# A transformer layer on eight cores: another order of arrival for x tiles and value weights in the first stage

**Profiler page.** How to read it: one execution, slowest core, us unless ns; L and a number is a source line. 1 busy time by engine, 2 the same in 40 slices (tenths; PEclk the granted TensorE clock), 3 DMA queues, 4 the chain that set the end, 5 groups by cost and what they waited for, 6 DMA issues and landing times.

```text
span 2103.2 us, 27666 instructions; the slowest of 8 cores (2083.7 to 2103.2 us)
## 1 busy us (share of the span) xinstructions
PE 2028.5 (96%) x10293; PEld 1010.5 (48%) x10480; DVE 1084.7 (52%) x1361; ACT 439.2 (21%) x672; POOL 216.9 (10%) x412
## 2 busy tenths in 40 slices
PE   3999999999999988799999999999999999999999
PEld 2545565656565533344444444444444444444444
DVE  4532656565656636667777777777777401010101
ACT  2331343433333310012222222222222000000000
POOL 1000000000000120111111121121121100000000
PEclk9999999999999999899999999999999999999999
DMA  9423777696766797748776666666566767465651
GB/s 228 154 59 61 106 119 107 101 127 103 108 103 106 138 125 162 126 99 151 150 143 92 87 84 90 87 84 94 84 87 90 157 127 154 80 147 90 131 101 60
DMA packets 244963, 236.81 MB, mean 113 GB/s; under 512 B 176608, under 2 KB 176736, under 8 KB 241760
## 3 DMA queue, kind: packets, MB, share of 16 engines
q0 software_dynamic: 58752, 142.63, 44.7%
q1 hardware_dynamic: 186080, 92.40, 20.4%
HBM read 306.28 MB, written 20.97 MB: 156 GB/s over the span
## 4 chain that ended last, share of the span: by engine, by line
PE 93%; DMA 5%; DVE 1%; issue 1%; SPq 0%; POOL 0%; ACT 0%; DVEq 0%; POOLq 0%; ACTq 0%
PE psA L575 20%; PE psW L411 10%; PE psA L613 10%; PE psB L575 10%; PE psW L423 5%; PE psW L401 5%; PE psW L613 5%; PE psB L613 5%; PE psW L575 5%; PE psA L373 3%; PE psW L462 3%; PE psA L444 2%; DMA xt<-xkv 2%; PE psB L373 2%; PE psA L539 1%; PE psW L539 1%
## 5 line engine op out<-in xcount | busy, mean ns | idle before, releaser
L575 PE MATMUL psA<-h,s 128*128 128x512 bf16 x973 | 232.7, 379 | 1.0
L411 PE MATMUL psW<-h,wk 128*128 128x512 bf16 x1007 | 229.1, 379 | 0.9
L575 PE MATMUL psA<-h,a 128*128 128x512 bf16 x971 | 222.8, 379 | 2.2 <-DVE h L871 0.8
L575 PE MATMUL psB<-t,a 128*128 128x512 bf16 x973 | 222.9, 379 | 1.0
L886 DVE TENSOR_TENSOR osb<-psA,x2r 128x512 f32<-128x512 f32 x16 | 11.1, 692 | 396.6 <-PE psA L613 396.6
L613 PE MATMUL psA<-wd,hidden 128*128 128x512 bf16 x753 | 190.7, 379 | 0.8
L411 PEld LDWEIGHTS psW<-h,wk 128*128 128x128 bf16 x1024 | 100.2, 98 | 117.4
L575 PEld LDWEIGHTS psA<-h,a 128*128 128x128 bf16 x992 | 96.9, 98 | 118.6 <-issue 2.1
L946 ACT ACTIVATE p<-psA,stats 128x1280 bf16<-128x1280 f32 (+1 forms) x64 | 105.4, 1648 | 229.3 <-DVE stats L707 229.3
L575 PEld LDWEIGHTS psA<-h,s 128*128 128x128 bf16 x992 | 97.1, 98 | 117.0
L575 PEld LDWEIGHTS psB<-t,a 128*128 128x128 bf16 x992 | 97.1, 98 | 117.0
(11 more groups left out here) (131 smaller groups left out, 2377.5 us busy)
## 6 DMA issues: line engine op xcount, KB each, us to landing
wd<-wd_t POOLq DMA_DIRECT2D x64, 512.0 KB, 5.2
a<-wg_t POOLq DMA_DIRECT2D x124, 256.0 KB, 6.8
a<-wu_t POOLq DMA_DIRECT2D x124, 256.0 KB, 7.3
xt<-xkv SPq DMA_DIRECT2D x16, 1024.0 KB, 6.4
wq<-wq_t POOLq DMA_DIRECT2D x16, 512.0 KB, 7.9
wk<-wk_t POOLq DMA_DIRECT2D x16, 512.0 KB, 7.7
xr<-xkv POOLq DMA_DIRECT2D x16, 512.0 KB, 6.4
x2r<-x2s SPq DMA_DIRECT2D x32, 256.0 KB, 7.1
```

What stands on the lines that cost most here:

```text
L411: mm = pe.matmul(bank(k, b), sb["wk"][:, cc, :], h1[:, cc, c * 512:(c + 1) * 512], start=(cc == 0), stop=(cc == NKT - 1))
L575: mm = pe.matmul(bank(k, b), left[:, c, :], right[:, c, :], start=(c == 0), stop=(c == 7))
```

**Starting point.**

| | us |
|---|---|
| time, median of 3 runs | 2148.01 |
| lowest and highest of the 3 | 2103.28, 2446.27 |
| time of the profiled execution | 2104.77 |
| span of its slowest core (all cores: 2083.7 to 2103.2) | 2103.2 |
| TensorE busy | 2028.5 (96%) |
| VectorE busy | 1084.7 (52%) |
| ScalarE busy | 439.2 (21%) |
| chain that ended last, share of TensorE | 93% |
| the same, share of DMA | 5% |

**Task.**

```python
x = x + attention(layernorm(x), wq, wk, wv, wo)     # 4 x 2048 x 2048, 16 heads of 128, causal softmax
x = x + (silu(h @ w_gate.T) * (h @ w_up.T)) @ w_down.T   # h = layernorm(x), hidden width 8192
```

**Patch.** The x tiles have five buffers in place of three. Tile 0 comes in SyncE's queue; tiles 1 and 2 come in GpSimd's queue, between the first and the second half (256 columns each) of the group 0 value weights; tiles 3 to 15 follow in SyncE's queue once tile 1 has landed. The group 1 weights are loaded after the eleventh norm. VectorE does statistics and norm of tiles 0 to 2 one after the other, and from tile 3 on the statistics run one tile ahead of the norm. Transposes use four banks of PSUM (4 to 7) in place of two; value tiles use banks 0 to 3. TensorE computes group 0 of tiles 0 to 2 in halves of 256 columns, then one transpose and one group 0 tile in turn, and all 16 tiles of group 1 at the end. One logarithm on a constant is run by ScalarE at the start. The fifth x buffer and the normalized tiles lie in parts of `v` that are not yet written.

```diff
@@ -56,8 +56,10 @@
     "xt0":    (X0 + 32768, [128, D], F32),
     "xt1":    (X0 + 40960, [128, D], F32),
     "xt2":    (X0 + 49152, [128, D], F32),
-    "htm0":   (X0 + 57344, [128, D], BF16),
-    "htm1":   (X0 + 61440, [128, D], BF16),
+    "xt3":    (X0 + 57344, [128, D], F32),
+    "xt4":    (V0 + 57344, [128, D], F32),
+    "htm0":   (V0 + 49152, [128, D], BF16),
+    "htm1":   (V0 + 53248, [128, D], BF16),
 
     "wv0":    (X0, [128, NKT, 256], BF16),
     "wv1":    (X0 + 8192, [128, NKT, 256], BF16),
...
@@ -243,7 +246,8 @@
 
         k.d_eye = sem("d_eye")
         k.d_msk = sem("d_msk")
-        k.d_x = sems("d_x", 3)
+        k.d_x = sems("d_x", 5)
+        k.d_xs = sems("d_xs", 2)
         k.d_wva = sems("d_wva", 8)
         k.d_wq = sem("d_wq")
         k.d_wk = sem("d_wk")
...
@@ -349,41 +354,58 @@
     h1 = sb["h1"]
     v = sb["v"]
 
-    def turn(n, groups):
-        for g in groups:
+    def turn(n):
+        for g in range(4):
             at = 4 * n + g
             if g == 0:
                 pe.wait_ge(k.v_norm, n + 1)
-            if at >= 2:
-                pe.wait_ge(k.a_t, at - 1)
+            if at >= 4:
+                pe.wait_ge(k.a_t, at - 3)
             for i in range(4):
                 c = 4 * g + i
-                mm = pe.matmul(bank(k, 6 + g % 2, i * 128, (i + 1) * 128),
+                mm = pe.matmul(bank(k, 4 + g, i * 128, (i + 1) * 128),
                                sb["htm%d" % (n % 2)][:, c * 128:(c + 1) * 128], eye[:, :],
                                start=True, stop=True)
             mm.then_inc(k.p_t, 1)
 
+    def v_pair(t, p):
+
+        if p == 0:
+            pe.wait_ge(k.a_t, 4 * t + 4)
+        for c in range(NKT):
+            if t == 0 and c % 8 == 0:
+                pe.wait_ge(k.d_wva[2 * p + c // 8], 16)
+            mm = pe.matmul(bank(k, t, 256 * p, 256 * p + 256), h1[:, c, t * 128:(t + 1) * 128],
+                           sb["wva0"][:, c, 256 * p:256 * p + 256], start=(c == 0), stop=(c == NKT - 1))
+        if p == 1:
+            mm.then_inc(k.p_va[0], 1)
+
     def v_tile(t, g):
         pe.wait_ge(k.a_t, 4 * t + 4)
-        if t >= 3:
-            pe.wait_ge(k.a_va if g == 0 else k.v_va, t - 2)
+        if t >= 4:
+            pe.wait_ge(k.a_va if g == 0 else k.v_va, t - 3)
+        elif g == 1:
+            pe.wait_ge(k.a_va, 13 + t)
         for c in range(NKT):
-            if t == 0 and c % 4 == 0:
-                pe.wait_ge(k.d_wva[4 * g + c // 4], 16)
-            mm = pe.matmul(bank(k, 3 * g + t % 3), h1[:, c, t * 128:(t + 1) * 128],
+            if g == 1 and t == 0 and c % 4 == 0:
+                pe.wait_ge(k.d_wva[4 + c // 4], 16)
+            mm = pe.matmul(bank(k, t % 4), h1[:, c, t * 128:(t + 1) * 128],
                            sb["wva%d" % g][:, c, :], start=(c == 0), stop=(c == NKT - 1))
         mm.then_inc(k.p_va[g], 1)
 
     pe.wait_ge(k.d_eye, 16)
-    for n in range(NKT):
-        turn(n, (0, 1))
-        if n >= 1:
-            v_tile(n - 1, 0)
-        turn(n, (2, 3))
-        if n >= 4:
-            v_tile(n - 4, 1)
+    for n in range(3):
+        turn(n)
+        v_pair(n, 0)
+    v_pair(0, 1)
+    v_pair(1, 1)
+    turn(3)
+    v_pair(2, 1)
+    for n in range(4, NKT):
+        turn(n)
+        v_tile(n - 1, 0)
     v_tile(15, 0)
-    for t in range(12, 16):
+    for t in range(NKT):
         v_tile(t, 1)
 
     def work_bank(n):
@@ -661,32 +683,36 @@
         dve.bn_aggr(col(C_MV + 2 * (n % 2), 2), col(C_ST + 24 * (n % 2), 24)).then_inc(k.v_st, 1)
 
     def stats(n):
-        dve.wait_ge(k.d_x[n % 3], 16 * (n // 3 + 1))
+        if n in (1, 2):
+            dve.wait_ge(k.d_xs[n - 1], 16)
+        else:
+            dve.wait_ge(k.d_x[n % 5], 16 * (n // 5 + (0 if n % 5 in (1, 2) else 1)))
         for q in range(4):
             dve.bn_stats(col(C_ST + 24 * (n % 2) + 6 * q, 6),
-                         sb["xt%d" % (n % 3)][:, q * 512:(q + 1) * 512]).then_inc(k.v_st, 1)
+                         sb["xt%d" % (n % 5)][:, q * 512:(q + 1) * 512]).then_inc(k.v_st, 1)
         aggregate(n)
 
     def norm(n):
         dve.wait_ge(k.a_rs, n + 1)
         if n >= 2:
             dve.wait_ge(k.p_t, 4 * (n - 1))
-        dve.tensor_scalar(sb["htm%d" % (n % 2)][:, :], sb["xt%d" % (n % 3)][:, :],
+        dve.tensor_scalar(sb["htm%d" % (n % 2)][:, :], sb["xt%d" % (n % 5)][:, :],
                           col(C_MV + 2 * (n % 2)), col(C_RS + n % 2),
                           AOP.subtract, AOP.mult).then_inc(k.v_norm, 1)
 
     def v_tile_copy(t):
         dve.wait_ge(k.p_va[1], t + 1)
-        dve.tensor_copy(sb["v"][:, 4:8, t * 128:(t + 1) * 128], bank(k, 3 + t % 3)).then_inc(k.v_va, 1)
-
-    for n in range(NKT):
+        dve.tensor_copy(sb["v"][:, 4:8, t * 128:(t + 1) * 128], bank(k, t % 4)).then_inc(k.v_va, 1)
+
+    for n in range(3):
         stats(n)
-        if n >= 1:
-            norm(n - 1)
-        if n >= 6:
-            v_tile_copy(n - 6)
-    norm(15)
-    for t in range(10, 16):
+        norm(n)
+    stats(3)
+    for n in range(3, NKT):
+        if n + 1 < NKT:
+            stats(n + 1)
+        norm(n)
+    for t in range(NKT):
         v_tile_copy(t)
 
     def k_copy(h, c):
@@ -903,22 +929,27 @@
     def turn_copies(n):
         for g in range(4):
             act.wait_ge(k.p_t, 4 * n + g + 1)
-            act.copy(sb["h1"][:, 4 * g:4 * g + 4, n * 128:(n + 1) * 128], bank(k, 6 + g % 2)).then_inc(k.a_t, 1)
+            act.copy(sb["h1"][:, 4 * g:4 * g + 4, n * 128:(n + 1) * 128], bank(k, 4 + g)).then_inc(k.a_t, 1)
 
     def v_tile_copy(t):
         act.wait_ge(k.p_va[0], t + 1)
-        act.copy(sb["v"][:, 0:4, t * 128:(t + 1) * 128], bank(k, t % 3)).then_inc(k.a_va, 1)
+        act.copy(sb["v"][:, 0:4, t * 128:(t + 1) * 128], bank(k, t % 4)).then_inc(k.a_va, 1)
 
     act.wait_ge(k.v_eps, 1)
-    for n in range(NKT):
+    act.activation(col(C_WARM), col(C_EPS), AF.Ln).then_inc(k.a_warm, 1)
+    for n in range(3):
         deviation(n)
-        if n >= 1:
-            turn_copies(n - 1)
-        if n >= 3:
-            v_tile_copy(n - 3)
-    turn_copies(15)
-    for t in range(13, 16):
-        v_tile_copy(t)
+        turn_copies(n)
+    deviation(3)
+    for n in range(3, NKT):
+        if n + 1 < NKT:
+            deviation(n + 1)
+        turn_copies(n)
+        if n == 3:
+            v_tile_copy(0)
+        v_tile_copy(n - 2)
+    v_tile_copy(14)
+    v_tile_copy(15)
 
     def q_copy(h, c):
         n = n_q(h, c)
@@ -1003,15 +1034,16 @@
 
 def sp_program(sp, k):
     sb = k.sb
-    for n in range(NKT):
-        if n >= 3:
-            sp.wait_ge(k.v_norm, n - 2)
-        sp.dma_start(out=sb["xt%d" % (n % 3)][:, :],
-                     in_=k.xkv[n * 128:(n + 1) * 128, :]).then_inc(k.d_x[n % 3], 16)
+    for n in [0] + list(range(3, NKT)):
+        if n == 3:
+            sp.wait_ge(k.d_xs[0], 16)
+        if n >= 5:
+            sp.wait_ge(k.v_norm, n - 4)
+        sp.dma_start(out=sb["xt%d" % (n % 5)][:, :],
+                     in_=k.xkv[n * 128:(n + 1) * 128, :]).then_inc(k.d_x[n % 5], 16)
         if n == 0:
             sp.dma_start(out=sb["eye"][:, :], in_=k.eye[:, :]).then_inc(k.d_eye, 16)
-        if n == 2:
-            sp.dma_start(out=sb["mask"][:, :], in_=k.msk[:, :]).then_inc(k.d_msk, 16)
+    sp.dma_start(out=sb["mask"][:, :], in_=k.msk[:, :]).then_inc(k.d_msk, 16)
 
     for h in range(NH):
         for i in range(8):
@@ -1073,10 +1105,20 @@
     def chunk_done(n):
         pool.wait_ge(k.p_w[n % 2], n // 2 + 1)
 
-    for g in range(2):
-        for cc in range(4):
-            pool.dma_start(out=sb["wva%d" % g][:, 4 * cc:4 * cc + 4, :],
-                           in_=k.wva[g, cc, :, :, :]).then_inc(k.d_wva[4 * g + cc], 16)
+
+    def wva_load(p):
+        for cc in range(2):
+            pool.dma_start(out=sb["wva0"][:, 8 * cc:8 * cc + 8, 256 * p:256 * p + 256],
+                           in_=k.wva[p, cc, :, :, :]).then_inc(k.d_wva[2 * p + cc], 16)
+
+    wva_load(0)
+    for n in (1, 2):
+        pool.dma_start(out=sb["xt%d" % n][:, :], in_=k.xkv[n * 128:(n + 1) * 128, :]).then_inc(k.d_xs[n - 1], 16)
+    wva_load(1)
+    pool.wait_ge(k.v_norm, 11)
+    for cc in range(4):
+        pool.dma_start(out=sb["wva1"][:, 4 * cc:4 * cc + 4, :],
+                       in_=k.wvm[cc, :, :, :]).then_inc(k.d_wva[4 + cc], 16)
     pool.dma_start(out=sb["wq"][:, :, :], in_=k.wq[0, :, :, :]).then_inc(k.d_wq, 16)
     pool.dma_start(out=sb["wk"][:, :, :], in_=k.wk[0, :, :, :]).then_inc(k.d_wk, 16)
     pool.wait_ge(k.p_va[0], 16)
...
```

More of the change, by code:

```diff
@@ L119 @@
 }
-C_EPS, C_ST, C_MV, C_LN, C_RS, C_MX, C_SM, C_RC = 0, 2, 50, 54, 56, 60, 68, 76
+C_EPS, C_ST, C_MV, C_LN, C_RS, C_MX, C_SM, C_RC, C_WARM = 0, 2, 50, 54, 56, 60, 68, 76, 84
 PLAIN = [(0, 0), (1, 0), (0, 1), (1, 1)]
@@ L214, in build_nc @@
     k.wk = nc.dram_tensor("wk_t", [NH, 128, NKT, 128], F32, kind="ExternalInput")
-    k.wva = nc.dram_tensor("wva_t", [2, 4, 128, 4, 512], F32, kind="ExternalInput")
```

(9 more changed lines are left out.)

**Forecast.** The change acts only in the first stage: 124.8 us of TensorE's own work plus 40 us lost. With 19.5 us nearly kept, 8 us of gaps and 4 us of lower clock, loss falls to 31: 2103.3 - 9, about 2094 us, range 2078 to 2113.

**Outcome.** The kernel needs nearly the same time, 0.18% more.

The kernel became slightly slower. Over 22 runs each, the median is 2106.16 us after (lowest 2102.08) and 2103.06 us before (lowest 2097.18). The ratio is 1.0018 with a 95% interval of 1.001 to 1.0026, so the change costs 3.8 us (2.1 to 5.5).

The account below looks back on a forecast made before the run.

Parts of the forecast that it names:

- halves the weights that the first products need: First stage: value weights needed by the first products are halved; part of the basis for 8 us of gaps.
- 8 us of gaps: First stage: TensorE's estimated idle time from the first transpose until it is full at about 35 us.
- The forecast of 9 us: First stage: gain from a loss of 31 us in place of 40, giving about 2094 us.
- The first wait: TensorE's 19.5 us before the first transpose stay nearly unchanged: x tile 0 is as large, weights still load beside it.
- VectorE's order for the later tiles: First stage: waits after the first come from order too, VectorE normalizing tile n-1 only after the statistics of tile n.
- 4 us of lower clock: First stage: estimated loss to lower clock, added to 8 us of gaps.
- the forecast 31 us: First stage: total expected loss beyond TensorE's own 124.8 us of work, in place of 40 us before.
- The way named for the other side: First stage: VectorE and x queue can't follow a tile every 4.35 us; 2 us lost on each of twelve, about 2112 us.
- the later stages stay as they are: After the first stage, the later stages are untouched, so nothing else is won there.

**Why the prediction was wrong.**

The prediction was 2094 us, 9 us less than before; the time came out 3.8 us above before.

**The main cause.** The second half of the group 0 value weights was starved by the x tiles. It is loaded in 512-byte packets by GpSimd's queue, and from 23 us on SyncE's queue brings x tiles 3 and later in packets of about 8 KB. Each queue moved about 196 packets in 5 us, so the weights got 0.10 MB of 1.59 MB. The last quarter of group 0 landed at 50.76 us, TensorE stood still for 14.3 us, and the 24 matmuls after that took 5.08 us, at a granted clock of 0.72 in that stretch, where 24 of the same shape had taken 2.78 us before the wait. Together that is 16.6 us (14.3 + 5.08 - 2.78), more than the 12.7 us that the change saved on waits for normalized tiles (30.8 to 18.1). With each half laid out in one piece in SBUF, so that a packet has up to 4 KB, and nothing else changed, the wait vanished, the stage ended at 154.40 us instead of 169.47, and the kernel took 0.9957 of before (0.994 to 0.9975). With the small packets kept, but the x tiles held back until they had landed, they landed at 28.5 us and the kernel took 0.9971 of before (0.9959 to 0.9983). With the x tiles cut into 2 KB pieces and the weights left as they were, the weights got 0.20 MB in the same 5 us and the wait fell to between 1.5 and 8.1 us on the eight cores, but an x tile came late near the end and the time was 1.0014 of before (1.0004 to 1.0024). So the full loss takes both: small packets, and large ones beside them.

The counts of packets in 5 us were nearly equal in each of three pairs (198 and 195 in the kernel after, 121 and 123 before, 346 and 389 with x in 2 KB pieces), while the bytes were 1.49 and 0.10, 0.90 and 0.44, 0.64 and 0.20 MB. That the queues take turns is the theory that fits these counts; the turns themselves, and how many packets go in one, no run here shows.

**The step that failed** is the sentence that the change "halves the weights that the first products need" and so leaves 8 us of gaps until TensorE is full at about 35 us. It counted bytes, left out the length of the pieces, and so put the wait for the second half of these weights at nothing; it was 14.3 us. The diff shows the length: a slice of 256 columns in a tile with rows of 512. The trace of the kernel before shows equal packet counts in both queues with 0.90 and 0.44 MB. Put together, they would have said that weights in 512-byte pieces get about a sixteenth of the bytes that x tiles get beside them (512 bytes to 8 KB), and tiles 3 and later, issued as soon as tile 1 has landed, make sure that x is beside them. With each half in one piece, TensorE was full from 43.38 us on and the kernel gained 9.0 us. The forecast of 9 us fits the change with whole pieces, though partly by luck: two errors cancel, as the next two points show.

**The first wait.** The prediction left the 19.5 us before the first transpose nearly as they were. They fell to 12.8 us. VectorE's order of time in the kernel before (start us, us, instruction, and the idle time before it with what ended it) shows why:

```profile
7.05 2.47 DVE L666 BATCH_NORM_STATS2 stats<-xt 128x6 f32<-128x512 f32 x4 [5.86 <-DMA xt<-xkv]
9.63 0.26 DVE L661 BATCH_NORM_AGGREGATE stats<-stats 128x2 f32<-128x24 f32 x1
15.28 2.47 DVE L666 BATCH_NORM_STATS2 stats<-xt 128x6 f32<-128x512 f32 x4 [5.39 <-DMA xt<-xkv]
17.85 0.26 DVE L661 BATCH_NORM_AGGREGATE stats<-stats 128x2 f32<-128x24 f32 x1
18.03 1.28 DVE L674 TENSOR_SCALAR htm<-xt,stats 128x2048 bf16<-128x2048 f32 x1
```

and in the kernel after:

```profile
7.70 2.47 DVE L691 BATCH_NORM_STATS2 stats<-xt 128x6 f32<-128x512 f32 x4 [6.51 <-DMA xt<-xkv]
10.28 0.26 DVE L683 BATCH_NORM_AGGREGATE stats<-stats 128x2 f32<-128x24 f32 x1
11.33 1.35 DVE L699 TENSOR_SCALAR htm<-xt,stats 128x2048 bf16<-128x2048 f32 x1 [0.79 <-ACT stats L927]
```

X tile 0 had landed by 7.05 us before as well; its norm waited until 18.03 us behind the statistics of tile 1. A smaller part is a table load of ScalarE (1.28 us): it stood between these statistics and the norm, at 9.97 us, and runs at 1.28 us after, with the logarithm on a constant. The prediction named VectorE's order for the later tiles and did not apply it to the first: 6.7 us of gain were left out.

**The gaps after it.** From the first transpose until TensorE is full, the prediction had 8 us of gaps and 4 us of lower clock. In the kernel after the gaps other than the wait for weights came to 8.9 us: 5.3 us for the second norm and 3.6 us in three waits for ScalarE's copies. With whole pieces the gaps were 11.3 us (7.7 us for two norms, 3.6 us for copies). The 4 us of lower clock were the author's estimate, and no run shows them as a term. What the traces show of the clock before is 0.50 from 50 to 55 us, the first half of the stretch that reads 0.69; what they show with whole pieces is 0.50 from 24 to 29 us. There matmuls below full pace cost about 6.3 us, an estimate too: the stage of 154.40 us, less 124.8 us of TensorE's own work (32 value tiles of 3.45 us and 32 half transposes of 0.45 us) and 23.3 us of waits (19.7 + 3.6). The first transposes and products, up to 31 us, ran at about half pace (16 matmuls of 256 columns in 3.57 us, later 1.91). So even with whole pieces TensorE was full only at 43 us, not at 35. The whole loss there, 29.6 us (154.40 - 124.8), comes near the forecast 31 us because the first wait, 12.0 us in place of 19.5, made up for the rest.

**The way named for the other side,** that VectorE and the x loads could not follow a tile every 4.35 us, did not happen: from 59 us on the kernel after took a tile every 4.35 us without a wait. The sum given for it was off as well: 2 us on each of twelve tiles are 24 us, which with the 9 us gained gives about 2118 us, not 2112. Nothing speaks against the assumption that the later stages stay as they are: from the end of the first stage to the end of the kernel the slowest cores of all variants took 1933.9 to 1935.2 us, and that of the kernel before 1938.5 us, where the cores of one execution differ by more.

**What to carry to other kernels.**

When two queues load at once, compare their packet sizes, not only their bytes: in the kernel after the two moved 198 and 195 packets in 5 us, and the queue with the shorter contiguous pieces got 0.10 MB beside 1.49. A slice of columns of a wider SBUF tile was cut into short pieces here (512 bytes in place of up to 4 KB); lay the slice out contiguously before it is loaded in parts. Before issuing more loads early, look for the load that the next instruction waits for, and see what will run beside it; and for each wait ask whether its data had long landed and only its place in the engine's order was late, as with x tile 0 in the kernel before (landed by 7.05 us, normalized from 18.03 us).

**What the runs showed of the hardware.**

Two DMA queues with work shared the engines by packets, nearly one for one over 5 us, at four pairs of mean sizes: 7.5 KB against 512 bytes (198 and 195 packets in 5 us), 7.4 KB against 3.6 KB (121 and 123), 1.8 KB against 512 bytes (346 and 389), 1.7 KB against 3.6 KB (206 and 216). The first is the kernel after, the second the kernel before, the others the run with x in 2 KB pieces. With whole pieces the counts from 25 to 30 us were 143 and 102, where nearly all weights had landed by the end of that stretch.

With no other queue beside them, in the run that held the x tiles back, about 1300 packets of 512 bytes moved in 5 us, nearly seven times their rate beside x (195). In the run with x in 2 KB pieces the last 119 weight packets took 10 us, from 35 to 45 us, while the other queue moved 1505; this tail is not explained.

In the kernel after the first products ran at about half of their later pace (16 matmuls of 256 columns in 3.57 us, later 1.91) although the granted clock of the stretch from 10 to 30 us reads 1.00; with whole pieces the stretch from 20 to 30 us, with the same pace, reads 0.56, and 0.50 from 24 to 29 us. The records of the clock alone do not show this start.
